# Thirteen split pairs in place of twelve, and another order of kinds, in a cross network on one Trainium2 core

**Profile.** The page is one execution under the profiler, slowest core; times in us unless marked ns, Lnnn a source line. Parts: engine busy times, 40 slices in busy tenths (PEclk is TensorE's granted clock), DMA queues, the critical chain, the costliest instruction groups (busy, mean ns, idle before and its releaser), DMA issues.

```text
span 660.6 us, 6378 instructions
## 1 busy us (share of the span) xinstructions
PE 614.8 (93%) x2006; PEld 377.8 (57%) x2006; DVE 567.8 (86%) x534; ACT 308.7 (47%) x395; POOL 444.3 (67%) x408
## 2 busy tenths in 40 slices
PE   0478899799999999999999999999999999989898
PEld 0235456466666666665666666666656566656564
DVE  0339599988999999999999999999999999979750
ACT  0323444544654446364545564544636454544422
POOL 6856287678687877868686868687787544555540
PEclk9997899999999999999999999999999999989999
DMA  9689838793674939294848667593929393540200
GB/s 199 151 245 361 252 124 260 238 320 129 202 273 134 339 75 381 54 365 100 305 150 265 204 215 258 145 328 84 384 46 372 88 325 120 174 145 1 70 0 1
DMA packets 125984, 130.13 MB, mean 197 GB/s; under 512 B 60734, under 2 KB 67662, under 8 KB 125951
## 3 DMA queue, kind: packets, MB, share of 16 engines
q1 hardware_dynamic: 116975, 128.23, 59.6%
q0 software_dynamic: 5120, 1.32, 1.8%
q10 hardware_dynamic: 3856, 0.18, 0.5%
HBM read 123.31 MB, written 6.39 MB: 196 GB/s over the span
## 4 chain that ended last, share of the span: by engine, by line
PE 90%; POOL 3%; ACT 2%; DVE 2%; DMA 2%; issue 1%; ACTq 0%; DVEq 0%; POOLq 0%
PE z L721 42%; PE z L711 14%; PE z L713 13%; PE z L712 13%; PE z L734 2%; DMA logits<-in_dense_ctx 2%; POOL low_g L358 1%; PE z L729 1%; PE z L728 1%; PE z L798 1%; DVE low_v L608 1%; PE raw_bank L788 1%; DVE w_low L597 1%; ACT xk L478 0%; ACT high_v L467 0%
## 5 line engine op out<-in xcount | busy, mean ns | idle before, releaser
L721 PE MATMUL z<-whole,w 128*128 128x512 f32 (+2 forms) x672 | 315.8, 594 | 0.8 <-ACT direct L506 0.8
L358 POOL TENSOR_TENSOR low_g<-raw,high_g 128x1024 fp32r<-128x1024 f32 x80 | 190.2, 2378 | 121.0 <-ACT high_g L467 121.0
L721 PEld LDWEIGHTS z<-whole,w 128*128 128x128 f32 (+2 forms) x672 | 127.7, 190 | 100.4 <-issue 86.0
L347 POOL DMA_INDIRECT emb<-in_tables,ids_all x160 | 156.1, 976 | 38.9 <-issue 33.0
L608 DVE TENSOR_TENSOR low_v<-raw_bank,high_v 128x1024 fp32r<-128x1024 f32 (+1 forms) x112 | 136.3, 1217 | 29.5 <-ACT high_v L467 29.4
L639 DVE TENSOR_TENSOR whole<-bc,xk 128x1024 f32<-128x1024 f32 (+1 forms) x144 | 157.4, 1093 | 1.2 <-PE z L721 1.2
L467 ACT ACTIVATE high_v<-raw_bank 128x1024 fp32r<-128x1024 f32 (+1 forms) x112 | 114.4, 1021 | 90.7 <-DVE raw_bank L626 86.9
L711 PE MATMUL z<-high_v,w_high 128*128 128x512 f32 (+1 forms) x224 | 122.7, 548 | 13.7 <-DVE low_v L608 13.7
L467 ACT ACTIVATE high_g<-raw 128x1024 fp32r<-128x1024 f32 x80 | 84.6, 1057 | 108.0 <-DVE raw L632 63.7
L626 DVE TENSOR_TENSOR raw_bank<-bc,xk 128x1024 f32<-128x1024 f32 x96 | 117.6, 1225 | 6.7 <-ACT xk L478 5.1
L632 DVE TENSOR_TENSOR raw<-bc,xk 128x1024 f32<-128x1024 f32 x80 | 96.9, 1212 | 1.5 <-ACT xk L478 1.4
(11 more groups left out here) (70 smaller groups left out, 395.4 us busy)
## 6 DMA issues: line engine op xcount, KB each, us to landing
bc<-fields SPq DMA_DIRECT2D x64, 1024.0 KB, 7.8
rot<-fields SPq DMA_DIRECT2D x16, 1280.0 KB, 7.4
bc<-fields SPq DMA_DIRECT2D x16, 768.0 KB, 4.8
rot<-fields SPq DMA_DIRECT2D x16, 512.0 KB, 4.1
fields<-xt SPq DMA_DIRECT2D x64, 80.0 KB
bc<-fields SPq DMA_DIRECT2D x32, 128.0 KB, 5.1
rep<-fields SPq DMA_DIRECT2D x48, 80.0 KB
emb<-in_tables,ids_all POOLq DMA_INDIRECT x160, 3.7
```

The lines of the kernel that those rows point to most:

```text
L347: pool.indirect_dma_start(emb[c % 2][:, j * DIM:(j + 1) * DIM], None, A["tables"], bass.IndirectOffsetOnAxis(rows_all[:, c, j:j + 1], 0)). ...
L358: pool.tensor_tensor(low["g"][0:m, k % PART_SLOTS["g"]], raw[0:m, k % RAW_SLOTS], high["g"][0:m, k % PART_SLOTS["g"]], ALU.subtract).then_ ...
L721: ins = nc.tensor.matmul(z[layer][:, :], w[layer][0:m, WHOLE_AT[layer, t], :], whole[0:m, k % WHOLE_SLOTS, u], start=(t == GT * TAKEN[laye ...
```

**Timings so far.**

| | before |
|---|---|
| median of 3 runs | 663.9 us |
| the profiled execution | 662.35 us |
| its span | 660.6 us |
| TensorE matmuls busy | 614.8 us (93%) |
| VectorE busy | 567.8 us (86%) |
| GpSimd busy | 444.3 us (67%) |
| ScalarE busy | 308.7 us (47%) |
| mean granted TensorE clock | 0.987 |

**Computes.**

```python
z = jnp.einsum('bhd,bkd,hks->bsd', x0, xk, W) + b[None, :, None]
z = jax.nn.relu(z)
if idx != n_layers - 1:
    half = z.shape[1] // 2
    xk = z[:, :half, :]
    direct.append(z[:, half:, :])
else:
    direct.append(z)
```

**Modification.**

`KIND` turns one whole group of layer 1 into a split one: layer 1 has 3 `v`, 3 `g` and 4 `w` groups (before 3, 2 and 5), layer 2 keeps 3, 3 and 4. So a phase has 13 split groups with layer 0's, six of them of kind `g`. In both layers the letters stand in another order, and `TAKEN` is new. GpSimd's list gets the third low part of layer 1, and the gathers are dealt out anew (two in place of three before `fold2`, two in place of one before `fold01`, for instance). On ScalarE the third split group of layer 2's middle now comes before `layer1_direct`, so that one high part, not two, comes after it. The weight arrays follow: 28 split tiles in place of 26 (the stacks' two among them), 19 whole tiles in place of 21.

```diff
--- before.py
+++ after.py
@@ -40,9 +40,9 @@
 GROUPS = {0: G0, 1: G1, 2: G1}
 
 
-KIND = {0: "vwww", 1: "vgwwvwgvww", 2: "gvwgvgwvww"}
-
-TAKEN = {0: (1, 0, 2, 3), 1: (0, 1, 2, 3, 4, 5, 6, 8, 7, 9), 2: (2, 1, 0, 3, 4, 6, 5, 8, 7, 9)}
+KIND = {0: "vwww", 1: "vwgvgwvgww", 2: "vgwvwggvww"}
+
+TAKEN = {0: (1, 0, 2, 3), 1: (1, 0, 2, 3, 5, 4, 6, 8, 7, 9), 2: (2, 0, 1, 4, 3, 8, 5, 9, 6, 7)}
 WHOLE_SLOTS = 4
 RAW_SLOTS = 2
 PART_SLOTS = {"v": 2, "g": 2}
@@ -382,12 +382,13 @@
             low_part(1, 0, 0)
             gather(3, range(0, 2))
             low_part(1, 0, 1)
-            gather(3, range(2, 5))
+            gather(3, range(2, 4))
+            low_part(1, 0, 2)
             stack_part(1, 0)
+            gather(3, range(4, 6))
             low_part(2, 0, 0)
-            gather(3, range(5, 8))
+            gather(3, range(6, GATHERS))
             low_part(2, 0, 1)
-            gather(3, range(8, GATHERS))
             low_part(2, 0, 2)
             fold01(0)
             stack_part(2, 0)
@@ -395,34 +396,34 @@
             low_part(1, 1, 0)
             gather(4, range(3, 6))
             low_part(1, 1, 1)
-            gather(4, range(6, 8))
+            low_part(1, 1, 2)
             stack_part(1, 1)
-            gather(4, range(8, GATHERS))
+            gather(4, range(6, GATHERS))
             fold01(1)
             for p in range(1, CHUNKS + 1):
                 more, third, second = p + 4 in IN, p + 1 in IN, p in IN
                 if more:
-                    gather(p + 4, range(0, 3))
+                    gather(p + 4, range(0, 2))
                 fold2(p - 1)
                 if third:
                     low_part(1, p + 1, 0)
                 if more:
-                    gather(p + 4, range(3, 5))
+                    gather(p + 4, range(2, 5))
                 if third:
                     low_part(1, p + 1, 1)
+                    low_part(1, p + 1, 2)
+                    stack_part(1, p + 1)
                 if more:
                     gather(p + 4, range(5, 6))
-                if third:
-                    stack_part(1, p + 1)
                 if second:
                     low_part(2, p, 0)
+                if more:
+                    gather(p + 4, range(6, 8))
+                if second:
                     low_part(2, p, 1)
-                if more:
-                    gather(p + 4, range(6, 9))
-                if second:
                     low_part(2, p, 2)
                 if more:
-                    gather(p + 4, range(9, GATHERS))
+                    gather(p + 4, range(8, GATHERS))
                 if third:
                     fold01(p + 1)
                 if second:
@@ -561,11 +562,11 @@
                 if p + 2 in IN:
                     layer0_out(p + 2)
                 if p in IN:
-                    high_parts(2, p, 2, 4)
+                    high_parts(2, p, 2, 5)
                 if p + 1 in IN:
                     layer1_direct(p + 1)
                 if p in IN:
-                    high_parts(2, p, 4)
+                    high_parts(2, p, 5)
                 if p + 3 in IN:
                     left_factor(p + 3)
                 if p in IN:
```

**Outcome.** Faster: a run takes 1.4% less time than it did.

The changed kernel takes 654.32 us (median of four runs, 653.83 to 654.75), the kernel before 663.81 us (four runs, 661.54 to 664.43). The ratio is 0.9863, with the 95% interval 0.9838 to 0.9888: 1.4% faster, clear of noise. The forecast was 653.4 us, in a range of 649.5 to 661.0. The profiled execution took 654.62 us, 7.7 less than the one before (662.35).

The account below looks back on a forecast made before the run. TensorE bounds the twelve steady phases, VectorE following closely. Savings 1.7 (start) + 4.7 + 4.1 (steady) + 0 (end) = 10.5 off a profiled 662.35 give 651.9; plus 1.55 to the median, 653.4 us; own range 650 to 656.5, with rivals 649.5 to 661.

Parts of the forecast that it names:

- M0: Start, up to VectorE's first product of layer 1: two more tiles of split weights add 0.5 us.
- The steady phases: Twelve phases with TensorE busy throughout: the converted group saves 0.34 us each, 35.71 to 35.37, 4.1 us in all.
- A: How far TensorE's layer 0 runs behind VectorE's in a steady phase: 6.1 us before, settling at 5.5.
- VectorE's wait: Steady phase, at the low part of v7 in layer 2: VectorE can afford 0.25 us.
- GpSimd's margin: TensorE's second stack each phase: GpSimd's g6 low part, two gathers, `fold01` and stack fit by 0.3 to 0.4 us.
- Rival C: GpSimd becomes the bound: its longer chain makes TensorE wait at each phase's second stack; 668 us, chance 0.11.
- M0 to M1: VectorE's first layer 1 product to its low part in chunk 1's layer 0: w1 first saves 2.2 us (1.8 to 2.6).
- M1 to M2: VectorE's low part in chunk 1's layer 0 to TensorE's chunk 4 layer 0: saves 4.7 us, bounds 2 and 6.
- The end: Chunk 15: 0.7 us gained in layer 1, 0.8 lost in layer 2; taken as zero, bounds -2 and +2.
- B: VectorE's wait at v7 does not shrink, period stays near 35.7 us, only the start gains; 657.5 us, chance 0.15.
- D: The order at the start brings nothing, waits only change places, steady gain stays; 659.1 us, chance 0.13.
- E: Steady loss and start gain cancel; 664 us, chance 0.06.

Follow-up runs that it names:

- e4: Changed kernel with three gathers, not two, between GpSimd's last low part of layer 2 and `fold01`, one fewer before the second low part: 665.51 us.
- e6: Changed kernel with ScalarE's copy of the transposed dense values moved behind its first row copies: 653.23 us.
- the last kernel: Changed kernel with dense copy moved, two low parts ahead of gathers in phase 1, g5 before w8 in layer 2 of chunks 14 and 15: 648.36 us.
- e1: Changed kernel with group 4 of layer 1 left whole, so the new order with twelve split groups a phase: 656.49 us.
- e3: Changed kernel with TensorE taking layer 1's group 0 (v0) before group 1 (w1) in every chunk: 656.1 us.
- e5: Changed kernel with `layer1_direct` back in its old place on ScalarE, ahead of g6's high copy: 654.32 us.

**Why the prediction was right.**

The forecast's mechanism held in the steady phases in every part. At the start and the end its direction was right and it had promised too much, and luck made the total look better than the working was. It took 10.5 us off the profiled execution, and the profiled one of the changed kernel is only 7.7 us faster. By stages of the span, measured less predicted saving is -1.5 to M0, +0.4 to M1, -0.8 to M2, -0.2 in the steady phases and -0.5 at the end: the misses add up to 2.5 us. Then the forecast added 1.55 us from the profiled execution to the median, as in the kernel before. In the changed kernel the median lies 0.3 us below its profiled execution. That difference of 1.85 us brought the forecast to within 0.9 of the measured 654.32. Part of it is that M0 came 1.1 us later in that one execution than on average; no part of the prediction foresaw it.

**The steady phases.** Predicted 35.37 us and 4.1 us in all; measured 35.36 and 3.92. The reason is shown, not argued: the pair alone gives it, the order alone does not, and no wait of TensorE lies between 160 and 578 us.

**The lead and VectorE's wait.** Predicted A = 5.5 and a wait of at most 0.25; measured 5.45 and 0.17. The layout by hand from spacings of the old trace was good to 0.1 us for them. Putting `layer1_direct` back moved A as the layout says, and nothing else.

**GpSimd's margin.** Predicted 0.3 to 0.4 us; the timelines above show 0.42, and e4 0.51. Rival C had a chain longer by 1.4 cost each phase 1.05 - 0.34 = 0.7 against the kernel before; with 1.25, the phase is 36.38 - 35.71 = 0.67 longer. The 0.28 us that a wait costs beyond its length were missing in that working, and the larger margin offset most of it. The rival was real and its price right; it did not come because the chain was as long as its spacings said. GpSimd's cover over a phase was misjudged (2.5 us; 4.0 came): the idle time between gathers had been put at 2.5 us a phase, and the windows of before leave 1.6 (35.7 less 27.45 busy and 6.65 waited).

**M0.** Predicted +0.5, measured +2.0 in the profiled execution and about +1.0 on average: the term that was mis-sized most. The copy of the weights' high parts took 2.96 us (2.75 before), as laid down. But the copy ahead of it on ScalarE waits for a transpose of the dense values, and these arrived at 16.40 us in place of 15.21. The matmul that waits for them, before and then after:

```profile
15.21 1.05 PE L758 MATMUL raw_bank<-ident,logits 128*80 128x128 f32 x4 [15.21 <-DMA logits<-in_dense_ctx]
```

```profile
16.40 1.05 PE L759 MATMUL raw_bank<-ident,logits 128*80 128x128 f32 x4 [16.40 <-DMA logits<-in_dense_ctx]
```

With 12 pairs they arrive at 15.2 and 15.3, with 13 pairs at 15.6 to 16.6 (nine executions). I had costed the larger weight arrays on the engines alone, and not what is queued behind or beside their transfer. That the arrays' size delays it is an inference from these eleven arrivals. That ScalarE's wait for it lay on the path is shown by e6, and by the last kernel, where the values came latest (16.6) and M0 did not. Less 1.65 where the star stands, M0 is on average 49.0 with 13 pairs (the two kernels with the moved copy left out), 48.0 with 12 (two executions): the term is about +1.0. The execution profiled first had 1.1 more, which its arrival does not explain, as the repeat had nearly the same (16.12) and 48.34; that part stays open.

**M0 to M1.** Predicted 2.2 (1.8 to 2.6), measured 2.64. w1 starts 2.40 us after VectorE's first product (2.3 predicted). The prediction made the gain 1.8 if the clock fell again, and expected that loss of 0.8 in some executions. It fell behind this wait in six of the eight executions with w1 first and cost nothing: M0 to M1 is 23.0 us in them, as in the two in which it stayed, but for 23.35 in e1. The sum was nearly right and its attribution was not: v0 first loses only 1.3, and the other 1.3 goes with the longer spell at half clock in the kernel before (e3).

**M1 to M2.** Predicted 4.7, measured 3.94. The wait near 129 us was laid at 0.9 and 1.7 (the terms named, 3.58 less 1.25 and 1.7, give 0.63, not 0.9) and came as 0.74 and 1.24, at full clock. So the waits gave 1.6, more than the 1.0 laid down, and the slow clock behind them, put at 1.75, is gone. By subtraction the two other terms, 1.2 for layer 2 of chunk 0 and 0.7 for the converted groups, came to some 0.6 and not 1.9; which of them fell short was not isolated. The stretch also varies: it is 81.1 to 82.5 us in the four executions that leave its order on GpSimd and TensorE as in the changed kernel (it, its repeat, e5, e6). Its first wait is now for a whole group; the kernel before waited 1.11 us near there (86.47) for a low part, so nothing was lost by it:

```profile
88.44 1.98 PE L722 MATMUL z<-whole,w 128*128 128x512 f32 x4 [0.74 <-DVE whole L640]
```

**The end.** Predicted 0 (-2 to +2), measured +0.50. The wait of 3.04 shrank to 1.24 (1.4 predicted), and the new waits for w8 in layer 2 of chunks 14 and 15 are 0.95 and 1.65 us (1.1 and 1.9 predicted). The kernel with g5 ahead of w8 gains 2.6 us: the order that suits the steady phase costs that much where no layer 0 stands between.

**Rivals.** B (657.5) fell with the wait at v7. D (the start brings nothing) fell with e1: its only gain is at the start, and it is over 7 us by the trace. E would have needed two misses that cancel. C stayed a matter of 0.5 us.

**What to carry to other kernels.**

Where one engine is busy throughout a phase and waits for none, a saving on it counts in full, and a layout by hand from spacings of the old trace can tell, here to 0.1 us, whether the others keep up; do the same for the engine with the thinnest cover and price the one step that would use it up. An order tuned for the steady phase is a poor guide at the start and the end: there each wait has its own cause, and here three small edits of order that apply only there gave 6 us, half as much again as the steady saving. When arrays grow, look also at what their transfer may delay and not only at the instructions that work on them. A forecast from one trace to the median of many runs carries the spread of the start twice: compare stages with stages, and say which part of a hit was chance.

**What the runs showed of the hardware.**

**One and the same wait lowers the clock or does not.** In layer 0 of chunk 0 TensorE waits 2.68 us in every one of the eleven profiled executions. Its row and a window of 3 us behind it, first where the clock stayed (the changed kernel), then where it fell (the same kernel again):

```profile
44.48 0.50 PE L712 MATMUL z<-high_v,w_high 120*128 120x512 f32 x1 [2.68 <-DVE low_v L609]
...
46.00:49.00 3.00, 3.00 (x9) 1.32 (x8) 0.00 (x0) 0.25 (x1) 0.00 (x0) 1.00 0.31 46
```

```profile
42.70 0.51 PE L712 MATMUL z<-high_v,w_high 120*128 120x512 f32 x1 [2.68 <-DVE low_v L609]
...
45.00:48.00 3.00, 3.00 (x5) 1.11 (x5) 0.00 (x0) 0.00 (x0) 0.46 (x1) 0.67 0.39 102
```

It fell in five of the eleven, those with the star. VectorE then waits 6.7 us for ScalarE's `xk`, not 5.1, so it costs 1.65 us. The Trainium skill ("TensorE: Matmul & The Clock Gate", What's actually happening) says that the monitor's window runs freely and is not tied to the kernel; the traces agree, as behind the same wait the clock fell in 5 of 11. In the last kernel the clock fell behind this wait and stayed at 1.00 behind the one of 2.08 us at 49 us; in the changed kernel it was the other way round. The runs of the order alone fall in two clusters, 654.9 to 655.5 and 657.5 to 657.6 us, three each. Their mean granted clock is 0.997 in all three of the first and 0.990 to 0.995 in the second, so that the slower ones lost more clock; that it was behind this wait is likely and was not shown. It blurs any edit of the start by 1.65 us or more, and the cut at M0 is what made e6 readable.

**A wait costs TensorE more than its idle time**: 1.02 us of period for 0.74 of idle in e4.

**A fall of the clock costs what the path makes of it.** Before VectorE's first product of layer 1 it cost 1.65 us. Behind the wait of 2.08 us it cost nothing, as M0 to M1 is 23.03 us with the clock at 0.50 (the changed kernel) and 22.99 with it at 1.00 (the last kernel):

```profile
54.00:57.00 3.00, 2.23 (x10) 1.54 (x9) 3.00 (x3) 2.03 (x2) 2.85 (x2) 1.00 1.08 204
```
